# A transformer layer with routed experts: the norm's root moves to GpSimd, row groups are swapped, the loop order is dealt anew

### What does this kernel compute?

```python
Q, K, V = (proj(W_Q), proj(W_K), proj(W_V))      # (4, 16, 1024, 8)
Q = _apply_rope(Q, cos, sin); K = _apply_rope(K, cos, sin)
scores = jnp.einsum('bhsd,bhtd->bhst', Q, K) / jnp.sqrt(jnp.float32(D_K))
attn = jax.nn.softmax(jnp.where(causal[None, None], scores, -jnp.inf), axis=-1)
x = _layernorm(x + jnp.einsum('bsd,ed->bse', heads(attn, V), W_O), axis=-1)
gate_probs = jax.nn.softmax(x @ Wg + bg, axis=-1)          # two of eight experts
h = jax.nn.gelu(jnp.einsum('bsf,efh->bseh', x, W1) + b1)
expert_out = jnp.einsum('bseh,ehf->bsef', h, W2) + b2[None, None]
x = _layernorm(x + jnp.einsum('bsef,bse->bsf', expert_out, selected), axis=-1)

def _layernorm(x, axis=-1, eps=1e-05):
    m = jnp.mean(x, axis=axis, keepdims=True)
    v = jnp.var(x, axis=axis, keepdims=True)
    return (x - m) / jnp.sqrt(v + eps)
```

### What does the change do?

The root of the norm is computed by GpSimd for the first three sequences, with one integer step in place of two and Newton steps of four instructions in place of three. VectorE does the root of the last sequence only, with the same single starting step. GpSimd's LNA waits for its own semaphore. Where QK follows an item of pass A of the first row group, with no other TensorE event between them, its two products are issued second group first. All strings of ORDER are new.

```diff
     "first": (
-        "qaaqaaam qaqvaapaaa qqp qaqaepsaap qaqapa qaaqrapaa qqaapma qqaapaa qoaq qaapalaq "
-        "qapqas qaqapar "
+        "qaaqaaapma qaaq qaapaq qaaqap qaaqaspaear qaqapaa qlapaqa qapaaqpma qavoqa qraapqaap "
+        "qaqa qaqaps "
     ),
...
     "after2": (
-        "qaqaacapaa qmaqaapa qaqpa qqaapacoecc qaqarapca qocoaq qaaapmaqaaps qqaaapca qaaqcpaa "
-        "qqap qvaaqs qrcaqp "
+        "qqaacacpa qaaqa qpq qaaqappaeacc qqapraasa qqamp qcaqccaapcac qqaapaa qoaqcaaparc qaqap "
+        "qaoaq qaasqap "
     ),
...
+def second_first():
+    swapped, last = set(), None
+    for e, _ in EVENTS[:END]:
+        if e[0] not in ("A", "VALUES", "MT", "QK", "PV", "OT", "T1", "WO", "T2", "LG", "RK"):
+            continue
+        if e[0] == "QK" and last is not None and last[0] == "A" and A_ITEMS[last[2]][0] == 0:
+            swapped.add(e[1])
+        last = e
+    return swapped
+FLIP = second_first()
...
-                    for par in (0, 1):
+                    for par in ((1, 0) if i in FLIP else (0, 1)):
                         rows = slice(64 * par, 64 * par + 64)
                         last = mm(score[:, slot_, par, 0:n], kst[rows, u % NG, slot_, j * P:(j + 1) * P],
...
+        def root_start(v, y, var, step, sync):
+            i32 = mybir.dt.int32
+            step(v.tensor_scalar(y.bitcast(i32), var.bitcast(i32), -0.5, float(0x5f3759df), ALU.mult, ALU.add))
+            sync()
...
+        def pool_root_step(v, y, var, t, step, sync):
+            step(v.tensor_tensor(t, y, y, ALU.mult))
+            sync()
+            step(v.tensor_tensor(t, t, var, ALU.mult))
+            sync()
+            step(v.tensor_scalar(t, t, -0.5, 1.5, ALU.mult, ALU.add))
+            sync()
+            step(v.tensor_tensor(y, y, t, ALU.mult))
+            sync()
...
                 elif kind in ("LNM", "LNV", "LNR"):
...
+                    if kind != "LNM" and bt < B - 1:
+                        return
...
+                    elif kind == "LNR":
+                        sync()
+                        if half == 0:
+                            root_start(pp, rstd[:, :], dev[:, 1, :], step, sync)
+                        for _ in range(1 + half):
+                            pool_root_step(pp, rstd[:, :], dev[:, 1, :], nwt[:, :], step, sync)
...
                         pool.wait_ge(xr_free, bt + 1)
-                        pool.wait_ge(ln, (bt + 1) * (BT + 11))
+                        pool.wait_ge(pool_ln, (bt + 1) * POOL_LN)
                     normalise(pp, c)
```

More of the change, by code:

```diff
@@ L114 @@
 DIAG = [sum(diagonal(i) for i in range(k + 1)) for k in range(NB)]
+OF_HEADS = {"HN": "h"}
 ORDER = {
     "first": (
-        "qaaqaaam qaqvaapaaa qqp qaqaepsaap qaqapa qaaqrapaa qqaapma qqaapaa qoaq qaapalaq "
-        "qapqas qaqapar "
+        "qaaqaaapma qaaq qaapaq qaaqap qaaqaspaear qaqapaa qlapaqa qapaaqpma qavoqa qraapqaap "
+        "qaqa qaqaps "
     ),
     "plain": (
-        "pe qaaqaaoam qaqvaapaaa qqp qaqaepsaap qaqapa qaaqrapaa qqaapma qqaapaa qoaq qaapalaq "
-        "qapqas qaqapar "
+        "pe qaaqaaapma qaoaq qaapaq qaaqap qaaqaspaear qaqapaa qlapaqa qapaaqpma qavoqa "
+        "qraapqaap qaqa qaqaps "
     ),
     "after0": (
-        "epaaa qaqlaohma qaaqp qaaaapaapaqa qqaapea qschqvaap qaaacaaqacarcccoac qaqap qaqapm "
-        "qlcaaqp qccaqaapp qcaaaq qsaaqaapcaa "
+        "peaaa qoqhaahmpclr qaapaqaa qcqaa qaqappaa qceaqaa qacsmcqcap qacaqpcraa qapcaaqoa "
+        "qaaqapca qqaapaapaa qcqac qavqaaapa "
     ),
     "after1": (
-        "qaqaccapaaccersm qcqaarapa qvcacpq qaaaqp qeaapqaa qapcaqap qaacqpmo qlcaaacqp qaaqarp "
-        "qaqccpc qqaacca qppaqeasa "
+        "qacasqlapeaavcccmca qaqap qaaqccps qaqavlaeppaa qqacp qaaaqpa qaqap qrcaaaqp qaaqap "
+        "qqcapm qcqaarappaaoas qaqeaacacocm "
     ),
     "after2": (
-        "qaqaacapaa qmaqaapa qaqpa qqaapacoecc qaqarapca qocoaq qaaapmaqaaps qqaaapca qaaqcpaa "
-        "qqap qvaaqs qrcaqp "
+        "qqaacacpa qaaqa qpq qaaqappaeacc qqapraasa qqamp qcaqccaapcac qqaapaa qoaqcaaparc qaqap "
+        "qaoaq qaasqap "
     ),
     "after3": (
-        "caaa qaqapam qqaale qaqvaacpaapa qapaqacpaecca qaqapac qccaocsoqaaa qcpaaq qapraqaa "
-        "qpmqa qaapqraca qpqa qasaqp "
+        "a qaqcapealam qpaaqa qpqaac qcsaqapcpaace qqapac qaaqaca qapaaqaoc qcaqarapmo "
+        "qaqvaarpaa qapaaqpcaa qqpa qacsqa "
     ),
     "last": (
-        "qpemq qoqpc qqrccccp qpccqp qcetq qophq qpcqnc qpqnc qpq qpqn qqpeppo "
+        "cp qeqmp qcq qpq qcqpept qqhop qqocrpcc qqpcc qcnq qcpqn qqpcn qqepppo "
     ),
@@ L188, in after @@
         return plan
-    chain = [e for bt in range(B - 1) for _, events in sorted(after(bt).items()) for e in events if e[0] != "HN"]
+    ahead = [(kind, B - 1, 0) for kind in AHEAD]
+    chain = [e for bt in range(B - 1) for _, events in sorted(after(bt).items()) for e in events if e[0] not in OF_HEADS]
     to_come = {
@@ L202, in schedule @@
         "c": chain,
-        "n": [(kind, B - 1, 0) for kind in AHEAD if kind != "HN"],
-        "h": [("HN", bt, half) for bt in range(B - 1) for half in (0, 1)] + [("HN", B - 1, 0)],
+        "n": [e for e in ahead if e[0] not in OF_HEADS],
         "t": [("TA",)],
     }
+    for kind, letter in OF_HEADS.items():
+        to_come[letter] = [(kind, bt, half) for bt in range(B - 1) for half in (0, 1)] + [(kind, B - 1, 0)]
     for u in range(NU):
@@ L213, in schedule @@
     ev.append(("END",))
-    ahead = [(kind, B - 1, 0) for kind in AHEAD]
     for i, (_, events) in enumerate(sorted(after(B - 1).items())):
@@ L468, in build @@
         POOL_ROUTE = 13
+        POOL_LN = 8 + 5 + 8
         spare_in = sem("spare_in")
@@ L1002, in moments, with root_step @@
             sync()
+        def root_start(v, y, var, step, sync):
+            i32 = mybir.dt.int32
+            step(v.tensor_scalar(y.bitcast(i32), var.bitcast(i32), -0.5, float(0x5f3759df), ALU.mult, ALU.add))
+            sync()
+        def root_step(v, y, var, t, step, sync):
+            step(v.tensor_tensor(t, y, y, ALU.mult))
+            sync()
+            step(v.scalar_tensor_tensor(t, t, -0.5, var, ALU.mult, ALU.mult))
+            sync()
+            step(v.scalar_tensor_tensor(y, t, 1.5, y, ALU.add, ALU.mult))
+            sync()
+        def pool_root_step(v, y, var, t, step, sync):
+            step(v.tensor_tensor(t, y, y, ALU.mult))
+            sync()
+            step(v.tensor_tensor(t, t, var, ALU.mult))
+            sync()
+            step(v.tensor_scalar(t, t, -0.5, 1.5, ALU.mult, ALU.add))
+            sync()
+            step(v.tensor_tensor(y, y, t, ALU.mult))
+            sync()
         def running_sums(v, half, chain):
@@ L1078, in _ @@
                           ).then_inc(masks_ready, 1)
[L1081 to L1096, removed]
             bc = lambda a: a.unsqueeze(2).broadcast_to([P, BT, E])
@@ L1221, in _ @@
             PER_ROUTE = sum(sum(n) for n in ROUTE_STEPS.values())
-            PER_LN = BT + 5 + 6
+            LAST_LN = 4 + 6
             def step6(ins):
@@ L1236, in scales @@
                 sync6()
-                root_start(rstd_, dev_[:, 1, :], step6, sync6)
+                root_start(v, rstd_, dev_[:, 1, :], step6, sync6)
                 for _ in range(3):
-                    root_step(rstd_, dev_[:, 1, :], dev_[:, 2, :], step6, sync6)
+                    root_step(v, rstd_, dev_[:, 1, :], dev_[:, 2, :], step6, sync6)
             def visit(e, r):
@@ L1334, in visit @@
                     bt, half = e[1:]
-                    done = [bt * PER_LN + {"LNM": half * BT // 2, "LNV": BT, "LNR": BT + (bt == B - 1) * 8 + half * 5}[kind]]
+                    done = [bt * BT + {"LNM": half * BT // 2, "LNV": BT, "LNR": BT + (bt == B - 1) * 8 + half * 4}[kind]]
                     def step(ins):
@@ L1347, in visit @@
                     elif kind == "LNV":
-                        if bt < B - 1:
-                            return
                         sync()
@@ L1355, in visit @@
                         if half == 0:
-                            if bt < B - 1:
-                                ve.wait_ge(pool_ln, (bt + 1) * 8)
-                            root_start(rstd[:, :], dev[:, 1, :], step, sync)
+                            root_start(v, rstd[:, :], dev[:, 1, :], step, sync)
                         for _ in range(1 + half):
-                            root_step(rstd[:, :], dev[:, 1, :], nwt[:, :], step, sync)
+                            root_step(v, rstd[:, :], dev[:, 1, :], nwt[:, :], step, sync)
                     if kind == "LNR" and half == 1:
-                        assert done[0] == (bt + 1) * PER_LN + (bt == B - 1) * 8
+                        assert done[0] == B * BT + 8 + LAST_LN
                 elif kind == "TA":
@@ L1498, in visit @@
                     pp.tensor_tensor(part[2], rest, part[1], ALU.subtract).then_inc(msplit, 1)
```

(12 more changed lines are left out.)

### Where does the old version spend its time?

How to read it: one execution, slowest core, us unless ns; L and a number is a source line. 1 busy time by engine, 2 the same in 40 slices (tenths; PEclk the granted TensorE clock), 3 DMA queues, 4 the chain that set the end, 5 groups by cost and what they waited for, 6 DMA issues and landing times.

```text
span 692.7 us, 16769 instructions
## 1 busy us (share of the span) xinstructions
PE 625.7 (90%) x5543; PEld 343.4 (50%) x5543; DVE 559.1 (81%) x1358; ACT 463.5 (67%) x915; POOL 340.0 (49%) x659
## 2 busy tenths in 40 slices
PE   7977999999999999999999999999868888999970
PEld 3443443443443433444333444443247888999960
DVE  8887899999999988997989899898637854554575
ACT  1532678878578678665877867768937555666646
POOL 5962342242272568436357727255822577655540
PEclk9996799999999999998999999999989999999995
DMA  8896137402101021301002220000165578898945
GB/s 291 272 322 218 56 122 214 138 28 84 55 3 55 3 75 42 103 12 32 26 14 74 62 82 2 2 4 22 37 167 160 158 201 256 258 264 238 296 178 182
DMA packets 60037, 83.19 MB, mean 120 GB/s; under 512 B 9250, under 2 KB 38312, under 8 KB 59952
## 3 DMA queue, kind: packets, MB, share of 16 engines
q1 hardware_dynamic: 55632, 73.58, 35.1%
q0 software_dynamic: 4320, 8.53, 3.5%
HBM read 55.37 MB, written 26.77 MB: 119 GB/s over the span
## 4 chain that ended last, share of the span: by engine, by line
PE 45%; DVE 26%; POOL 9%; SPq 6%; issue 6%; DMA 4%; ACT 2%; ACTq 0%; POOLq 0%; DVEq 0%
DVE mx L1265 17%; PE banks L797 12%; PE banks L747 7%; PE banks L855 6%; PE banks L866 6%; PE banks L777 5%; POOL pairs L1541 4%; POOL xT_sb L1039 3%; SPq L541 3%; PE banks L742 2%; DMA region<-pairs 2%; PE banks L835 1%; PE banks L813 1%; DMA stack_k<-x_sb 1%; PE banks L689 1%
## 5 line engine op out<-in xcount | busy, mean ns | idle before, releaser
L1265 DVE TENSOR_REDUCE mx<-banks 128x1 f32<-128x512 f32 (+3 forms) x640 | 362.3, 629 | 35.2 <-PE banks L747 31.8
L913 ACT ACTIVATE region<-banks 128x1024 f32<-128x1024 f32 (+3 forms) x256 | 204.0, 838 | 66.3 <-PE banks L777 60.2
L747 PE MATMUL banks<-region 64*128 64x512 bf16 (+3 forms) x768 | 180.6, 333 | 2.2 <-DVE mx L1265 2.2
L777 PE MATMUL banks<-region 64*128 64x512 bf16 (+3 forms) x768 | 149.2, 332 | 5.3 <-DMA region<-mparts 2.8
L797 PE MATMUL banks<-region 128*32 128x512 f32 (+3 forms) x1024 | 115.8, 526 | 0.6 <-POOL region L1549 0.5
L913 ACT ACTIVATE cs_sb<-banks 128x1024 f32<-128x1024 f32 (+2 forms) x128 | 93.6, 763 | 23.4 <-PE banks L777 23.0
L1558 POOL DMA_INDIRECT results<-region,dest x71 | 70.1, 987 | 77.0 <-DVE region L1406 69.6
L1549 POOL TENSOR_SCALAR_AFFINE_SELECT region<-region 128x256 f32<-128x256 f32 x160 | 63.1, 409 | 61.3 <-ACT region L913 60.2
L742 PE MATMUL banks<-mask_sb,half_sb 64*128 64x128 bf16 (+1 forms) x384 | 82.7, 244 | 9.1 <-DVE mx L1265 4.1
L747 PEld LDWEIGHTS banks<-region 64*128 64x128 bf16 x768 | 60.0, 96 | 49.8 <-DVE mx L1265 39.0
L1549 POOL TENSOR_SCALAR_AFFINE_SELECT cs_sb<-cs_sb 128x256 f32<-128x256 f32 x96 | 38.6, 407 | 93.6 <-ACT cs_sb L913 92.8
(11 more groups left out here) (204 smaller groups left out, 706.3 us busy)
## 6 DMA issues: line engine op xcount, KB each, us to landing
w1e<-in_w SPq DMA_DIRECT2D x71, 322.0 KB
region<-stack_q SPq DMA_DIRECT2D x64, 112.0 KB
region<-stack_k SPq DMA_DIRECT2D x32, 224.0 KB
region<-pairs SPq DMA_DIRECT2D x71, 66.0 KB
stack_q<-x_sb SPq DMA_DIRECT2D x8, 384.0 KB, 3.6
stack_k<-x_sb SPq DMA_DIRECT2D x8, 384.0 KB, 4.4
region<-results SPq DMA_DIRECT2D x6, 512.0 KB, 5.5
stack_q<-x_sb SPq DMA_DIRECT2D x8, 256.0 KB, 3.6
```

What stands on the lines that cost most here:

```text
L747: last = mm(ring[:, bank, m * n:(m + 1) * n], qst[rows, v % NG, sb_ // 4, slot_, sb_ % 4 * P:(sb_ % 4 + 1) * P], kst[rows, v % NG, slot_, ...
L777: last = mm(score[:, slot_, par, 0:n], kst[rows, u % NG, slot_, j * P:(j + 1) * P], qst[rows, u % NG, c, slot_, s0 - c * CH:s0 - c * CH + ...
L913: nc.scalar.activation(probs[i % 6][:, :, 0:n], score[:, i % 2, :, 0:n], ACT.Exp, scale=SCALE).then_inc(exp_done, 1)
L1265: read(v.tensor_reduce(dst, src, AX.X, ALU.max, negate=True))
```

### How long did it take before?

| | before |
|---|---|
| time, median of 3 runs | 696.11 us (695.97 to 698.82) |
| the profiled execution | 694.45 us, span 692.7 us |
| TensorE busy | 625.7 us (90%) |
| VectorE busy | 559.1 us (81%) |
| ScalarE busy | 463.5 us (67%) |
| GpSimd busy | 340.0 us (49%) |
| chain that ended last | TensorE 45%, VectorE 26%, GpSimd 9% |

### What was predicted before the run?

VectorE and TensorE were taken to bind the attention loop together, VectorE setting the pace. The sum was 696 - 5 (root) - 4 (flip) + 2 (masks) = 689 us; predicted 689.5 us, range 681 to 697.

### Faster or slower?

Faster: a run takes 1.1% less time than it did.

| | before | after |
|---|---|---|
| time, median of 4 runs | 696.91 us (695.97 to 698.82) | 688.21 us (686.98 to 691.93) |
| ratio, with its 95% interval | | 0.9888 (0.9847 to 0.9929) |
| the profiled execution | 694.45 us | 691.93 us, span 690.0 us |
| loop: end of the first unit's maxima to the end of the last one's | 72.08 to 484.64, 412.56 us | 76.08 to 483.00, 406.92 us |

The kernel is 8.7 us faster by the medians. Ratios with an interval compare fast runs alone, without those that took over 1.5% longer than the fastest of their kernel, so they can differ from the quotient of two medians. The profiled execution after lay above its median: its first unit ended 4.0 us later, with a granted clock of TensorE of 0.78 up to 76 us against 0.90 up to 72 us before, and the code up to there is the same but for the flip. So the loop is compared, not the span.

What follows compares the result with a forecast made beforehand.

Steps and rivals of the forecast that it cites:

- What binds the kernel: Attention loop: VectorE and TensorE bind together, row maxima keep VectorE nearly full and it sets the pace; 19.6 us idle before them.
- The root frees 7 us of VectorE, of which 5 are real: Norm's root, first three batches: Newton and integer steps leaving VectorE free about 7 us, 5 counted as TensorE catches up.
- The norm is not later on GpSimd, perhaps 2 us for masks: GpSimd's 13 operations, some 4 us per batch, take no longer than the root on VectorE; masks queued behind cost 2 us.
- The way to a slower kernel that the prediction gave the new order: Masks behind GpSimd's root hold value products about 4 us per batch, maxima starve: 701 us; slower by over 0.5% given 0.14.
- The flip is worth 4 us: QK after first-group maxima: second group first saves about 0.2 us at some 90 places, 10 to 18 us TensorE, 4 counted.
- The new order is neutral: Loop order: the new strings of ORDER were otherwise taken as neutral, with no term in the sum.

### Why the time was foretold, and which steps were wrong

**Main cause.** The gain needs two of the three parts together: the root on GpSimd and the new loop order. The new order alone brought nothing (ratio 1.0006), the root on GpSimd alone made the kernel slower (709.6 us, ratio 1.0202), both together without the flip gave 689.1 us (0.9917), and with the flip 688.2 us (0.9888). In the new order, the root's way from VectorE to GpSimd is worth 0.9% without and 1.6% with the flip, 6 to 11 us.

**How it works.** The traces show two things. With the root on VectorE, VectorE breaks off its row maxima twice per sequence, for the moments from GpSimd and for the Newton steps. In the old order TensorE had other products to run meanwhile (busy 6.00 of 6.00 us there). In the new order the three banks that TensorE writes scores to stayed full, and it stood still for 2.04 us in each of three sequences, the same to 0.01 us in two kernels. With the root on GpSimd the twelve maxima there run in one piece, and the unit took 28.20 in place of 30.79 us at the same full clock. The other way round, the longer way of the root on GpSimd fits where it starts earlier: the old order has the moments begin 20.9 us into their unit, and the kernel after, with the new one, 16.2 to 17.3 us, so that the normalised rows came 23.4 to 24.5 us into the unit after, against 27.0 us before and 29.6 us with the root on GpSimd in the old order.

**What binds the kernel: right in part.** The prediction had VectorE and TensorE pace the loop together, with VectorE setting the pace. Together is borne out: at full clock a sequence became 1.9 us shorter (111.80 to 109.86 us) where root and order had changed, without the flip, and both engines became lighter, TensorE by 1.7 and VectorE by 1.5 us. That VectorE sets the pace is not so in the old order: there 4.8 us less work on it brought nothing (ratio 1.0018, with the root on GpSimd and two of its three Newton steps left out).

**The root frees 7 us of VectorE, of which 5 are real: about right in size, and only in the new order.** Between the two kernels in the new order without flip, VectorE's work in the loop fell from 380.39 to 374.44 us, 5.9 us, and the time by 6 us. In the old order about the same relief brought nothing even with the shortened root, whose rows came only 0.27 us later than before: VectorE's waits for scores rose from 24.0 to 33.5 us. The step left out that TensorE was nearly as full: in the unit that holds the norm, 28.84 of 29.95 us before, and in the one behind it 29.24 of 29.70 us.

**The norm is not later on GpSimd, perhaps 2 us for masks: wrong in the old order, right in the new one.** The prediction set 13 operations of GpSimd, about 4 us, against the root's stretch on VectorE, and took them as equal. The operations themselves were well sized, 10.7 us for three sequences against 12. From the start of the moments to the normalised rows it took 6.05 us before and 8.66 us in the old order with the root on GpSimd; in the new order it took 9.4 to 9.9 us with the root on VectorE, where its steps wait behind maxima, and 7.2 us with the root on GpSimd. In the old order 8.66 us was too late: masks stood behind the rows, a value product waited 2.22 us in each sequence, and one such stretch was followed by 13.5 us at about half clock. The way to a slower kernel that the prediction gave the new order, masks held behind the root and value products behind them, is what came in the old order; it was put at 701 us and measured 709.6.

**The flip is worth 4 us: not borne out.** The flip, which issues the two products of a QK second group first, is put in at 121 places, not 90, and the loops with and without it took 406.92 and 406.50 us. In three units without a chain, with 24 of the places, TensorE was busy 72.15 and 72.23 us. The ratios, 0.9888 and 0.9917, have intervals that overlap widely and would by themselves allow 4 us. The Trainium skill, "TensorE: Matmul & The Clock Gate", The mechanism, says that products in different row groups run at the same time; the trace agrees, with 0.39 us for two as for one. What the prediction took from 0.39 us for two products and 0.60 us for three, a stream saved at each place, was not seen; why not is open.

**The new order is neutral: wrong as a premise.** By itself it is (1.0006), but the prediction added up three independent parts, and order and root are not independent. That the total of 689.5 us came near 688.2 us is in part luck: it holds 4 us for a flip that brought none, and too little for root and order together, and without the new order the same sum would have missed by some 20 us.

**What stays open.** Which letters of the new order make the room, and whether the earlier moments alone would do, was not tried. Of the loss of 12 us in the old order, the trace puts about half to TensorE standing still (6.3 us) and half to longer products at a lower granted clock (5.7 us); no run took the one without the other.

### What carries over to other kernels?

Here work moved off a full engine paid only when the list by which the engines walk left room for it at the other one, so deal the order for the move and measure both together: the order alone changed nothing, the move alone cost 2%, and the pair gained about 1%. When a step goes to a slower queue, follow what stands behind it in that queue, not only its own length: here it was a mask that a value product waited for. A stream saved on paper, as the flip's, need not show in the time, and a run without the edit tells cheaply.

### What did the runs show that was not expected?

A short stop can be followed by a lower clock. With the root alone on GpSimd, after a stretch in which TensorE was busy 2.75 of 5.00 us, its granted clock was 0.50 and 0.51 (the level of 1.2 GHz) for 13.5 us. With the root on VectorE in the new order, the stops of 2.04 us were followed by a clock of 0.61 over 4.4 us in the second sequence, but by none in the first, where the clock stayed at 1.00.

Dependent operations on 8 columns start 0.28 us apart on GpSimd (304.54, 304.82 and 305.11 us in the profile after) and 0.20 us apart on VectorE (306.25, 306.45 and 306.65 us with the root there in the new order).

The Trainium skill, "Perfetto Trace Analysis", Optimizing Scalar/DVE Operations, says that with VectorE saturated a move to GpSimd may make sense, but that both share a port to the on-chip memory, so that it might not help. For the maxima no such price shows: in the new order without flip a 512-wide one took 683 ns with the root on either engine. For a step of the root a small one may: in the kernel before, the square, which reads two operands from that memory, took 0.27, 0.19 and 0.26 us where a mask ran on GpSimd beside it, and ended 0.01 to 0.02 us after the mask each time, as here in the second sequence:

```profile
306.49 0.27 DVE L1091 TENSOR_TENSOR nwt<-rstd 128x8 f32<-128x8 f32 x1
```

```profile
306.33 0.41 POOL L1549 TENSOR_SCALAR_AFFINE_SELECT cs_sb<-cs_sb 128x256 f32<-128x256 f32 x1 [0.20 <-ACT cs_sb L913]
```

In the new order with the root on VectorE, with no mask beside it, it took 0.15 to 0.17 us. The nine squares of a kernel took 2.1 us (238 ns each) in the one and 1.5 us (164 ns) in the other. That the port is what they wait for was not tried.
